# A fused attention and mixture-of-experts block: two stores last in a queue's order, the first weights loaded early, and a routing step taken earlier

**Profile.** How to read it: one execution, slowest core, us unless ns; L and a number is a source line. 1 busy time by engine, 2 the same in 40 slices (tenths; PEclk the granted TensorE clock), 3 DMA queues, 4 the chain that set the end, 5 groups by cost and what they waited for, 6 DMA issues and landing times.

```text
span 1444.6 us, 34285 instructions
## 1 busy us (share of the span) xinstructions
PE 1279.6 (89%) x12501; PEld 965.9 (67%) x12501; DVE 938.0 (65%) x1605; ACT 710.2 (49%) x1162; POOL 483.8 (33%) x581
## 2 busy tenths in 40 slices
PE   3899999999999999962129999999999999999995
PEld 2455655555566656532017898888988888898884
DVE  1677877777877777626866666575756657574441
ACT  2477777777777777642004333243333334343331
POOL 5134344444444444221011334333333333233222
PEclk9999999999999999985558999999999999999998
DMA  3234554555545444344201324232332313312112
GB/s 109 75 102 137 139 141 137 139 130 141 140 138 141 140 141 127 104 141 100 88 10 51 92 41 114 37 89 60 64 91 60 98 30 89 64 31 42 31 24 22
DMA packets 157546, 131.77 MB, mean 91 GB/s; under 512 B 33792, under 2 KB 144256, under 8 KB 157440
## 3 DMA queue, kind: packets, MB, share of 16 engines
q1 hardware_dynamic: 140928, 108.20, 26.3%
q0 software_dynamic: 15360, 21.31, 9.0%
q10 hardware_dynamic: 1152, 0.79, 0.2%
HBM read 71.64 MB, written 28.97 MB: 70 GB/s over the span
## 4 chain that ended last, share of the span: by engine, by line
PE 46%; DVE 4%; DMA 1%; issue 1%; ACT 0%; POOL 0%; DVEq 0%; POOLq 0%; PEldq 0%
PE ps_g L1342 15%; PE ps_y L1356 15%; PE ps_u L1342 15%; DVE junk L1462 2%; PE ps_z L1326 1%; PE ps_i L1309 1%; DVE hot L1550 1%; DVE cand L1485 0%; DVE inc L1480 0%; DVE wl L1474 0%; DMA out_rows<-y,sidx 0%; PE ps_i L1276 0%; DMA wflat<-wsel 0%; DMA got<-rows,gidx 0%; DMA wall<-wflat 0%
## 5 line engine op out<-in xcount | busy, mean ns | idle before, releaser
L918 DVE TENSOR_REDUCE mx<-ps_s 128x4 f32<-128x1024 f32 x256 | 312.4, 1220 | 112.6 <-PE ps_s L554 112.4
L748 ACT ACTIVATE pT<-ps_k 128x1024 f32<-128x1024 f32 x256 | 260.3, 1017 | 76.7 <-PE ps_k L569 76.4
L1431 ACT ACTIVATE sg<-ps_g 128x512 f32<-128x512 f32 x160 | 95.6, 597 | 402.5 <-PE ps_u L1342 402.5
L1619 DVE SCALAR_TENSOR_TENSOR hs<-ps_u,sg 128x512 f32<-128x512 f32 x160 | 109.7, 689 | 261.2 <-ACT sg L1431 261.0
L1247 POOL DMA_INDIRECT out_rows<-y,sidx x80 | 134.5, 1681 | 420.5 <-DVE y L1605 253.6
L1342 PE MATMUL ps_g<-zh,wh 128*128 128x256 f16 x640 | 175.1, 274 | 4.7 <-issue 1.7
L1356 PE MATMUL ps_y<-wh,hh 128*128 128x256 f16 x640 | 175.3, 274 | 2.8 <-DVE hl L1596 2.8
L1356 PE MATMUL ps_y<-wl,hh 128*128 128x256 f16 x640 | 175.2, 274 | 0.0
L1356 PE MATMUL ps_y<-wh,hl 128*128 128x256 f16 x640 | 175.2, 274 | 0.0
L1342 PE MATMUL ps_g<-zh,wl 128*128 128x256 f16 x640 | 175.1, 274 | 0.0
L1342 PE MATMUL ps_g<-zl,wh 128*128 128x256 f16 x640 | 175.1, 274 | 0.0
(11 more groups left out here) (189 smaller groups left out, 2524.3 us busy)
## 6 DMA issues: line engine op xcount, KB each, us to landing
xt<-in_x SPq DMA_DIRECT2D x32, 256.0 KB, 4.1
cT<-in_ctx SPq DMA_DIRECT2D x32, 256.0 KB, 2.9
qa<-qh SPq DMA_DIRECT2D x128, 64.0 KB
ka<-kh SPq DMA_DIRECT2D x128, 64.0 KB, 2.6
xr<-in_x SPq DMA_DIRECT2D x32, 256.0 KB, 2.8
rb<-rinv SPq DMA_DIRECT2D x32, 256.0 KB
out_rows<-x SPq DMA_DIRECT2D x32, 256.0 KB, 2.3
rows<-zr SPq DMA_DIRECT2D x32, 256.0 KB, 2.5
```

The lines of the kernel that those rows point to most:

```text
L748: nc.scalar.activation(pT[:, t % NPT, :, :, :].rearrange("p a c q -> p (a c q)"), ps_k[:], ACT.Exp, scale=SM_SCALE / M_SCALE).then_inc(p_d ...
L918: nc.vector.tensor_reduce(mx[:, t // 4, :, :, t % 4].rearrange("p c a -> p a c"), ps_s[:].rearrange("p (a c k) -> p a c k", a=KC, c=TC), A ...
L1431: nc.scalar.activation(sg[m % 2][:], ps_g[m % 2][:].rearrange("p (c q) -> p c q", c=2), ACT.Silu, scale=1.0 / (Z_SCALE * W_SCALE)).then_in ...
L1619: nc.vector.scalar_tensor_tensor(out=hs[m % 2][:], in0=ps_u[m % 2][:].rearrange("p (c q) -> p c q", c=2), scalar=H_SCALE / (Z_SCALE * W_SC ...
```

**Old kernel.**

| | before |
|---|---|
| time, median of 3 runs | 1446.55 us (1443.96 to 1453.17) |
| profiled execution | 1446.38 us, span 1444.6 us |
| mean granted TensorE clock | 0.948 |
| TensorE matmul busy | 1279.6 us (89%) |
| VectorE busy | 938.0 us (65%) |
| ScalarE busy | 710.2 us (49%) |
| GpSimd busy | 483.8 us (33%) |
| data moved by DMA | 131.77 MB, mean 91 GB/s |

**Reference program.**

```python
def attn(query, key, value, ...):           # 16 heads of 16
    q, k, v = heads(query @ Wq + bq), heads(key @ Wk + bk), heads(value @ Wv + bv)
    weights = softmax(einsum('bhqd,bhkd->bhqk', q, k) / sqrt(16))
    return merge(einsum('bhqk,bhkd->bhqd', weights, v)) @ Wo + bo

def ffn(x, router_w, wg, wu, wd):           # E = 8 experts, K = 2, capacity 1280 tokens each
    probs = softmax(xf @ router_w.T)
    topw, topi = top_k(probs, 2)            # weights normalised over the two
    # the tokens of an expert are ranked by weight; those past its capacity are dropped
    g, u = einsum('ecd,edf->ecf', disp, wg), einsum('ecd,edf->ecf', disp, wu)
    eo = einsum('ecf,efd->ecd', silu(g) * u, wd)
    return scatter_add(tokens, eo * topw)

x = x + tanh(g_xattn) * attn(layernorm(x), ctx, ctx, ...)
x = x + tanh(g_ffn) * ffn(layernorm(x), ...)
```

**Modification.** Three things change in the first part. The stores of `x1` and `rows` move in SyncE's order from between the high and the low key stack to the end of the step, behind the broadcast of the reciprocals (`rb`). The three weight loads of expert 0, 1 MB each, are issued at the end of steps 4, 5 and 6 and no longer of steps 32, 33 and 34. `ROUTE_STEP` becomes 33 and no longer 34, so that the large routing group runs after step 33 and has 56 tiles and no longer 58, and the small group has 8 and no longer 6.

```diff
-ROUTE_STEP = B + 2
+ROUTE_STEP = B + 1
+WEIGHT_STEP = 4
@@ SyncE, step(i, r, turn)
                     alone(sp)
                     stack(ka[r], 0, kh, k_stack)
                     stack(ka[r], 1, kh, k_stack)
-                if active(i, LAG_E):
-                    b = i - LAG_E
-                    rr, _ = lagged(r, turn, LAG_E)
-                    sp.wait_ge(x1_done, b + 1)
-                    alone(sp)
-                    sp.dma_start(token_rows(out, b, D), x1[rr][:]).then_inc(x1_out, 16)
-                    sp.wait_ge(z2_done, b + 1)
-                    alone(sp)
-                    sp.dma_start(token_rows(rows, b, D), zr[rr][:]).then_inc(rows_out, 16)
                 if active(i, 0):
 
                     sp.wait_ge(kl_done, i + 1)
...
                     sp.dma_start(rb[:, rr, :, :], rinv.rearrange("(j n) -> j n", j=8).unsqueeze(1)
                                  .to_broadcast([8, HD, KC * S])).then_inc(rb_in, 16)
 
-                if isinstance(i, int) and B <= i < B + PREP:
-
-                    load_weights(sp, dram, raw, 0, i - B, raw_in0)
+                if active(i, LAG_E):
+                    b = i - LAG_E
+                    rr, _ = lagged(r, turn, LAG_E)
+                    sp.wait_ge(x1_done, b + 1)
+                    alone(sp)
+                    sp.dma_start(token_rows(out, b, D), x1[rr][:]).then_inc(x1_out, 16)
+                    sp.wait_ge(z2_done, b + 1)
+                    alone(sp)
+                    sp.dma_start(token_rows(rows, b, D), zr[rr][:]).then_inc(rows_out, 16)
+                if isinstance(i, int) and WEIGHT_STEP <= i < WEIGHT_STEP + PREP:
+
+                    load_weights(sp, dram, raw, 0, i - WEIGHT_STEP, raw_in0)
```

**Predicted.** It took TensorE, busy 90% or more, to bound the loop and a chain of engine waits the tail. 1446.55 - 3.5 (stores) + 0 (loads) + 2.3 (route) + 0.3 (small group) = 1445.7 us, 1441 to 1451 in 8 of 10 cases.

**Outcome.** Slower: a run takes 0.89% more time than it did.

| | before | changed |
|---|---|---|
| time, median | 1448.03 us (1443.96 to 1453.17, 7 runs) | 1460.42 us (1452.37 to 1464.26, 7 runs) |
| ratio to before | | 1.0089, 95% interval 1.0068 to 1.0110 |
| profiled execution | 1446.38 us, span 1444.6 us | 1459.94 us, span 1458.2 us |

A forecast was written before the change was run, and what follows sets the result against it.

The forecast's parts named there:

- a gain of 3.5 us in the loop: Attention loop: stores behind the low key stack let it land sooner, ending TensorE's 3.5 us wait in 7 places.
- 0 for the weight loads: Steps 4 to 6: three 1 MB loads share the queue with transfers having about half a step to spare, priced at 0.
- a loss of 2.6 us in the tail: Tail: route a step sooner makes the last x1 2.3 us later; the small group of 8 tiles adds about 0.3 us.
- This alternative: Loop: each 1 MB load holds up the next step's stacks by its whole transfer, about 3.7 us; 1460 us, chance 0.03.
- The gain in step 35: Tail: zr no longer waits behind the route's exponentials, 3.4 us back.
- the sum: Tail: reciprocal 5.7 us later at 652.0, x1 following as before (662.34 - 646.35), less 3.4 us: last x1 at 664.6.
- the reciprocal came behind the route as forecast: Tail, VectorE: early route runs 639.31 to 652.0, and the reciprocal, next in order, moves from 646.35 to 652.0.

**Why the prediction was wrong.**

The prediction was 1445.7 us, between 1441 and 1451, "no change that matters". It summed a gain of 3.5 us in the loop from the moved stores, 0 for the weight loads and a loss of 2.6 us in the tail. The kernel takes 1460.42 us, 0.89% more than before. The main cause is the early weight loads: the changed kernel with only the loads put back to steps 32 to 34 ran at a ratio of 1.0022 to the kernel before, not 1.0089 (intervals 1.0004 to 1.0040 and 1.0068 to 1.0110), so they cost 0.67%, about 9.7 us (some 6 to 14 us by the two intervals); in the traces of the two the difference is 9.9 us at the end of the loop. The early route costs most of the rest: alone it ran at a ratio of 1.0029, 4.2 us.

1. *The weight loads were priced at 0, since the transfers beside them were thought to have about half a step to spare.* This step failed. The low key stack, the two transfers that lay the low halves of K into the rows which the next step's score matmuls read, had almost nothing to spare. In the kernel before, the timeline has

```profile
121.04 1.19 SPq L324 DMA_DIRECT2D ka<-kl  x2
...
124.47 0.39 PE L554 MATMUL ps_s<-ka,qa 48*128 48x256 f16 x4
```

   Its issue ended at 122.23 and the scores started 2.2 us later. The stack took 1.9 us to land, read in the changed kernel, where the scores waited for it: from the end of its issue at 143.04 to 144.91. SyncE's list of transfers, from the first query stack (issued from 108.39) to the end of the low key stack (122.23), takes 13.8 us of a step of 18, and it starts only when the queries are there. With the 1 MB loads the DMA engines ran at a full share, SyncE waited for the store of the row sums 11.8 us in three steps and not 1.1 us, the key stacks behind it in its list were issued late, and TensorE waited up to 3.1 us in a step; after the idle time its granted clock was 0.50 (1.2 of 2.4 GHz) from 145 to 150 us. With these loads alone moved the same wait was 9.3 us and the kernel 5.4 us slower.

2. *The price of the loads, had they held up the stacks, was given as the whole transfer, 3.7 us each, for a total of 1460 us; a loss of over 1% was given a chance of 0.03.* This alternative was the right one, and its total came out within 1 us, but in part by luck: a load took 6.0 to 9.1 us to land in the changed kernel and cost 3.2 us on average, and the tail was priced too low by about as much as the loads were priced too high. The way was partly another one: the stacks were not held up behind the load, they were issued late because SyncE stood waiting for a small store. With the loads alone early, but issued just ahead of the stacks, the stacks did land late (4.0 us to the scores and not 2.1), and the kernel took 1455.97 us in four runs, not all of it from the loads: its trace lost 6.5 us behind the loop. That the DMA engines were half idle was no measure of the slack; SyncE's list was.

3. *The route a step sooner was to cost 2.3 us, and 0.3 us for the larger last group.* The mechanism was right, but the size was not: 4.2 us alone (2.3 to 5.9 by its interval). The gain in step 35, where the normalisation no longer waits behind ScalarE's exponentials, was 3.3 us where the sum had 3.4, and the reciprocal came behind the route as forecast (14.7 us after the x1 of step 33, the last operation of that step's attention). What failed is step 34: from x1 to x1 it grew by 7.2 us, where the sum makes it 5.7, as the normalisation now waits behind the exponentials there. In the changed kernel it starts at 655.20, right after the second exponential, though its last input, the shift, was ready at 651.04. TensorE idled for 4.4 us meanwhile, and the output projection behind it then took 3.76 us and not the 1.97 us of the same step before, whose timeline has

```profile
645.06 1.97 PE L656 MATMUL ps_p<-wo_sb,an 128*128 128x256 f32 x8
...
647.07 0.75 DVE L956 SCALAR_TENSOR_TENSOR x<-ps_p,g_tanh,xb 128x512 f32<-128x512 f32 x1 [0.38 <-PE ps_p L656]
```

   The x1 started at 664.10, 2.2 us behind the reciprocal (661.91), where the sum had 0.7 us, as before (646.35 to 647.07).

4. *The two stores, moved behind the key stack, were to give 3.5 us.* This failed too. Alone they gave nothing that can be measured (ratio 0.9997, 0.9982 to 1.0012, at most 2.6 us). TensorE's wait for the stack from 20 to 640 us stayed at 3.6 us in total, 3.5 us before: it was not the time of the two issues ahead of the stack. What makes it is not known.

Left open: the loads cost 5.4 us alone (2.5 to 8.1) and 9.7 us within the changed kernel. The intervals overlap, so whether the moved stores, which now stand just ahead of the loads, make them dearer is not settled; the loads did take longer to land there, 6.0 to 9.1 us against 6.2 to 6.9 alone. Nor is it settled why the same 3 MB in twelve pieces of 256 KB, with SyncE's waits gone, cost as much by the median as the three whole loads (ratio 1.0033); one more issue of 0.6 us or more ahead of the stacks in each of six steps is one candidate, but the trace shows only 2.6 us lost in the loop.

**What to carry to other kernels.**

Before a transfer is moved into a busy loop because the DMA engines are only half busy there, follow the issuing engine's list through one step and compare the end of the last issue with the first use of what it brings; less the time that the transfer takes to land, that difference is the slack (here 2.2 less 1.9 us, a few tenths), and a wait in the middle of the list spends it. When a block of work moves past a synchronisation, charge every wait that it causes at the new place as well as crediting those at the old.

**What the runs showed of the hardware.**

A small store from another queue suffers from a large load. Two stores of 8 KB each on ScalarE's queue in the changed kernel were awaited for 8.0 us from the second one's issue (127.41 to 135.41, the longest of three steps) beside a 1 MB load on SyncE's queue, with a DMA share of 0.90 or more all the while up to 135; in the same step of the kernel before it was 3.1 us (129.09 to 132.22). With the loads alone moved it was 4.5 to 6.9 us in the three steps with a load, so part of the 8.0 us may come from the two 256 KB stores that stand ahead of the load in the changed kernel. The Trainium skill, page "DMA: Bandwidth & Descriptors", section "Issuing engines are not separate DMA queues", says that transfers started by different engines run on the same 16 DMA engines and interleave; the trace agrees.

In the route of the changed kernel, two VectorE operations that ran beside GpSimd's multiplication and addition (651.00 to 653.87) took 1.08 and 1.57 us; before, beside idle GpSimd, the same two took 0.64 us each, at slightly more elements. The Trainium skill, page "SBUF — State Buffer", section "Who interferes with whom", says that a VectorE instruction with two SBUF inputs contends with a GpSimd instruction that reads SBUF; the trace agrees.
